# Side work moved to other slots, the softplus in single operations, and sums of a state six units behind its scan

## The edit

The state gets a ring of nine tiles in place of two times four, and the sums of a state come six tiles behind its scan in place of four: the first two blocks behind the third and fourth scan of the next unit, the third block behind the first scan of the unit after. TensorE's pieces of side work are issued two slots earlier in its order (`fill_at`). The gate moves from the end of a group's first unit into its second one, in two pairs. The three ScalarE operations of a softplus tile, one behind the other before, get a slot each, and VectorE's sum for them one slot later. The tables of slots for softplus, gate projections, scores and set-up pieces change, and with them the choice of bank. ScalarE's copies of the output rows and the scores' matmuls are cut into smaller pieces. The computation is the same.

```diff
+NH = 9
+LAG = 2
-FL_SLOT = {4 * (h + 21) + 1 + m: (tp, m) for tp, h in HALVES for m in range(4)}
+FL_SLOT = {4 * (h + 20) + m: (tp, m) for tp, h in HALVES for m in range(8)}
-D_AT = ((28, 29, 33, 34), (93, 97, 101, 105), (166, 170, 174, 178), (214, 215, 218, 219))
+D_AT = ((32, 35, 38, 41), (90, 95, 100, 105), (167, 172, 177, 182), (206, 211, 217, 222))
-Z_SLOT = {36: 4, 37: 5, 74: 6, 75: 7, 78: 8, 79: 9, 83: 10, 84: 11, 198: 12, 199: 13, 202: 14, 203: 15,
-          248: 0, 249: 1, 252: 2, 253: 3}
+Z_SLOT = {46: 4, 51: 5, 58: 6, 65: 7, 72: 8, 75: 9, 79: 10, 84: 11, 187: 12, 196: 13, 198: 14, 201: 15,
+          238: 0, 249: 1, 252: 2, 255: 3}
...
-V_SUM = {slot + 7: gi for slot, gi in D_SLOT.items()}
+V_SUM = {slot + 8: gi for slot, gi in D_SLOT.items()}
...
-        h_sb = sb("h_sb", [P, 2, GT, L])
+        h_sb = sb("h_sb", [P, NH, L])
...
-                                             h_sb[:, s % 2, i, tb * P:(tb + 1) * P], ident[:, :])
+                                             h_sb[:, (4 * S + i) % NH, tb * P:(tb + 1) * P], ident[:, :])
...
+            def fill_at(it, at):
+
+                if at + LAG < SLOTS:
+                    fill(it, at + LAG)
+                elif it.b < NB:
+                    fill(It(it.b + 1, NB), at + LAG - SLOTS)
...
-                    if not back:
-                        fill(it, 4 * s + tb)
+                    if not back:
+                        fill_at(it, 4 * s + tb)
...
             def step(it, s):                                  # VectorE
                 S, n = STEPS * it.b + s, s % 16
                 last = it.scan if s else it.scan_before
+                earlier = it.scan if s > 1 else it.scan_before
                 for i in range(GT):
                     if it.scan:
                         dve.wait_ge(exp_done, 4 * S + i + 1)
                         dve.wait_ge(mul_done, 4 * S + i + 1)
-                        if i == 0:
-                            ge(dve, hT_ready, 4 * (S - 1))
-                        nc.vector.tensor_tensor_scan(h_sb[:, s % 2, i, :], dA_ps[:, i % 2, :], dBx[:, (4 * S + i) % NX, :], 0.0,
+                        if i < 2:
+                            ge(dve, hT_ready, 4 * (S - 2 + i))
+                        nc.vector.tensor_tensor_scan(h_sb[:, (4 * S + i) % NH, :], dA_ps[:, i % 2, :], dBx[:, (4 * S + i) % NX, :], 0.0,
                                                      ALU.mult, ALU.add).then_inc(scan_done, 1)
-                    if last and by_vector(S - 1, i):
-                        accumulate(S - 1, i)
+                    if i < LAG and earlier and by_vector(S - 2, LAG + i):
+                        accumulate(S - 2, LAG + i)
+                    if i >= LAG and last and n != 1 and by_vector(S - 1, i - LAG):
+                        accumulate(S - 1, i - LAG)
+                    if i >= LAG and earlier and n == 1:
+                        for k in (2 * (i - LAG), 2 * (i - LAG) + 1):
+                            gate(it, s, k)
                     beside(it, 4 * s + i)
-                if n == 0 and last:
-                    for i in range(GT):
-                        gate(it, s, i)
...
+                if n == 1 and it.scan:
+                    for tb in range(LAG):
+                        accumulate(S - 1, tb)
...
-                if slot in A_SP:                              # ScalarE
-                    g, i = A_SP[slot]
-                    if it.scan if g < 3 else it.ahead:
-                        softplus_parts(GROUPS * it.b + g + 1, g, i)
+                for part in range(3):
+                    if slot - part in A_SP:
+                        g, i = A_SP[slot - part]
+                        if it.scan if g < 3 else it.ahead:
+                            softplus_part(GROUPS * it.b + g + 1, g, i, part)
...
-                    if i == 1 and 0 <= S - 2 < NB * STEPS and not by_vector(S - 2, TB - 1):
+                    if i == 2 and 0 <= S - 2 < NB * STEPS and not by_vector(S - 2, TB - 1):
                         scale_part(S - 2)
```

More of the change, by code:

```diff
@@ L32 @@
 T_SLOT = {4 * (h + 19) + j: (tp, j) for tp, h in HALVES for j in range(4)}
-FL_SLOT = {4 * (h + 21) + 1 + m: (tp, m) for tp, h in HALVES for m in range(4)}
+FL_SLOT = {4 * (h + 20) + m: (tp, m) for tp, h in HALVES for m in range(8)}
 W_SLOT = {4 * (h + 22) + 18 * half + 4 * k + m: (tp, half, k, m)
           for tp, h in HALVES for half in range(2) for k in range(4) for m in range(4)}
-RT_SLOT = {4 * (h + 24) + 1: tp for tp, h in HALVES}
+RT_SLOT = {4 * (h + 24) + 3: tp for tp, h in HALVES}
 LR_SLOT = {4 * (h + 26) + 18 * half: (tp, half) for tp, h in HALVES for half in range(2)}
-E1_SLOT, E2_SLOT, E3_SLOT = 4, (8, 9, 10, 11), 24
+E1_SLOT, E2_SLOT, E3_SLOT = 6, (10, 13, 16, 19), 28
 X_SLOT = {4 * (25 + c) + 3: c for c in range(16)}
 XP_SLOT = {4 * (29 + 2 * q) + m: (q, m) for q in range(8) for m in range(4)}
-BCT_SLOT = 4 * 47 + 3
-Z_SLOT = {36: 4, 37: 5, 74: 6, 75: 7, 78: 8, 79: 9, 83: 10, 84: 11, 198: 12, 199: 13, 202: 14, 203: 15,
-          248: 0, 249: 1, 252: 2, 253: 3}
-D_AT = ((28, 29, 33, 34), (93, 97, 101, 105), (166, 170, 174, 178), (214, 215, 218, 219))
+BCT_SLOT = 4 * 47 + 1
+Z_SLOT = {46: 4, 51: 5, 58: 6, 65: 7, 72: 8, 75: 9, 79: 10, 84: 11, 187: 12, 196: 13, 198: 14, 201: 15,
+          238: 0, 249: 1, 252: 2, 255: 3}
+D_AT = ((32, 35, 38, 41), (90, 95, 100, 105), (167, 172, 177, 182), (206, 211, 217, 222))
 D_SLOT = {slot: (g, i) for g in range(4) for i, slot in enumerate(D_AT[g])}
-Z_FIRST = {36: 0, 37: 1, 40: 2, 41: 3, 66: 4, 67: 5}
-FOLD_AT = {4: 2, 5: 38, 6: 62, 7: 86}
+Z_FIRST = {44: 0, 47: 1, 50: 2, 53: 3, 62: 4, 66: 5, 70: 6, 74: 7, 83: 8, 84: 9, 88: 10, 95: 11}
+FOLD_AT = {4: 2, 5: 27, 6: 52, 7: 80}
 FOLD_SLOT = {at + m: (c, m) for c, at in FOLD_AT.items() for m in range(16)}
-SUMS_SLOT = {106 + 16 * half + m: (half, m) for half in range(2) for m in range(8)}
-AG_SLOT = 138
+SUMS_SLOT = {98 + 16 * half + m: (half, m) for half in range(2) for m in range(8)}
+AG_SLOT = 128
 GATHER_AT = 40
@@ L57 @@
 A_RS = {4 * (h + 21) + 2: tp for tp, h in HALVES}
-A_FL = {4 * (h + 23) + 2: tp for tp, h in HALVES}
+A_FL = {4 * (h + 23): tp for tp, h in HALVES}
 A_EXP = {4 * (h + 24) + 1: tp for tp, h in HALVES}
-A_XM = {4 * (h + 25) + 3: tp for tp, h in HALVES}
+A_XM = {4 * (h + 26) + 1: tp for tp, h in HALVES}
 A_OUT = {4 * (h + 32): tp for tp, h in HALVES}
-A_ZS = {3: 0, 67: 1, 78: 2, 82: 3, 99: 4, 131: 5, 223: 6, 233: 7}
-A_ZS_FIRST = {48: 0, 54: 1, 78: 2, 82: 3, 99: 4, 131: 5, 223: 6, 233: 7}
+A_ZS = {3: 0, 24: 1, 67: 2, 82: 3, 100: 4, 111: 5, 225: 6, 235: 7}
+A_ZS_FIRST = {58: 0, 67: 1, 76: 2, 84: 3, 100: 4, 111: 5, 225: 6, 235: 7}
 A_TAP = {4 * (27 + c) + 1: c for c in range(16)}
@@ L73, with dt_in_x, z_in_x @@
 V_CONV = A_TAP
-V_SUM = {slot + 7: gi for slot, gi in D_SLOT.items()}
-V_E2, V_NORM, A_NORM, V_SCALE = 16, 4 * 45, 4 * 45 + 2, 4 * 47
+V_SUM = {slot + 8: gi for slot, gi in D_SLOT.items()}
+V_E2, V_NORM, A_NORM, V_SCALE = 24, 4 * 45 + 2, 4 * 46, 4 * 47 + 2
 P_E2, P_NORM = V_E2 + 5, A_NORM + 4
 P_RS = {slot + 4: tp for slot, tp in A_RS.items()}
-def dt_in_x(g, i):
-    return g == 1 or (g in (0, 3) and i % 2 == 1)
+def dt_in_x(gn, g, i):
+    return g == 1 or (i >= 2 if g == 3 and gn else g in (0, 3) and i % 2 == 1)
+def z_in_x(tile):
+    return tile in (1, 3, 5, 7, 9, 12, 14)
 def stt_count(S, tb):
@@ L130, in z_tiles @@
         if self.b == 0:
-            own = {slot: (b, tile) for slot, (b, tile) in own.items() if tile >= 6}
+            own = {slot: (b, tile) for slot, (b, tile) in own.items() if tile >= 12}
             own.update({slot: (0, tile) for slot, tile in Z_FIRST.items()})
@@ L147, in fills @@
             rows += [(slot, "x", ("FL", b - 1, tp)) for slot, (tp, m) in FL_SLOT.items() if m == 0]
-        rows += [(slot, "mx"[tile % 2], ("Z", bz, tile)) for slot, (bz, tile) in self.z_tiles().items()]
-        rows += [(slot, "mx"[dt_in_x(g, i)], ("D", 4 * b + g + 1, i)) for slot, (g, i) in D_SLOT.items()
+        rows += [(slot, "mx"[z_in_x(tile)], ("Z", bz, tile)) for slot, (bz, tile) in self.z_tiles().items()]
+        rows += [(slot, "mx"[dt_in_x(4 * b + g + 1, g, i)], ("D", 4 * b + g + 1, i)) for slot, (g, i) in D_SLOT.items()
                  if (self.scan if g < 3 else self.ahead)]
@@ L166, in orders @@
     rows += [("x", ("XP", 0)), ("m", ("B", 0))]
-    rows += [("mx"[dt_in_x(3, i)], ("D", 0, i)) for i in range(GT)]
+    rows += [("mx"[dt_in_x(0, 3, i)], ("D", 0, i)) for i in range(GT)]
     place = {("X", 0, c): c for c in range(16)}
@@ L290, in build @@
         route1 = sb("route1", [P, 4, HB])
-        chunks = [h_sb[:, :, :, :].rearrange("p a i t -> p (a i t)").rearrange("p (e d) -> p e d", e=4),
+        chunks = [h_sb[:, 0:8, :].rearrange("p i t -> p (i t)").rearrange("p (e d) -> p e d", e=4),
                   dt_sb[:, :, :, :].rearrange("p a i t -> p (a i t)").rearrange("p (e d) -> p e d", e=4),
@@ L489, in step @@
                     load_szg(it.b, g, 0)
-                if n == 2 and (it.scan if g else it.scan_before):
```

(99 more changed lines are left out.)

## The program it belongs to

```python
h = einsum('c,cbsr,cdr->bsd', probs, take(E_in, x, axis=1), W_out)        # token embedding of low rank
# selective scan on layernorm(h)
x, z = split(layernorm(h) @ in_proj_w)
xc = silu(causal_conv4(x, conv_w, conv_b))
dt_r, B, C = (rmsnorm(part) for part in x_proj(xc))
dt = softplus(dt_r @ dt_proj_w + dt_bias)
for t in range(512):
    state = exp(dt[t] * A) * state + dt[t] * B[t] * xc[t]                 # 2048 x 16 states
    ys[t] = (state * C[t]).sum(over the 16 states)
h = h + ((ys + D * xc) * silu(z)) @ out_proj_w
# dense layer with one low-rank addition chosen for each token
n = layernorm(h)
h = h + n @ W + b + n @ A[:r].T @ B[:, :r].T                              # r from (8, 16, 32, 64), by a gate
```

## Baseline

| | |
|---|---|
| median of 3 runs | 4687.5 us (4671.63 to 4695.83) |
| the profiled execution's own time | 4693.72 us |
| its span in the profile | 4691.9 us |
| TensorE matmul, busy | 3814.9 us (81%) |
| VectorE, busy | 4037.0 us (86%) |
| ScalarE, busy | 2638.6 us (56%) |
| GpSimd, busy | 3486.6 us (74%) |
| 2048 scans on VectorE | 2448.6 us, 1211 ns each |
| 1472 sums of a state block on VectorE | 1073.9 us, 730 ns each |
| 2048 exponentials on ScalarE | 1406.6 us, 689 ns each |

### Profiler output for the unedited kernel

How to read it: one execution, slowest core, us unless ns; L and a number is a source line. 1 busy time by engine, 2 the same in 40 slices (tenths; PEclk the granted TensorE clock), 3 DMA queues, 4 the chain that set the end, 5 groups by cost and what they waited for, 6 DMA issues and landing times.

```text
span 4691.9 us, 52919 instructions
## 1 busy us (share of the span) xinstructions
PE 3814.9 (81%) x15905; PEld 2194.5 (47%) x15905; DVE 4037.0 (86%) x4832; ACT 2638.6 (56%) x3902; POOL 3486.6 (74%) x2980
## 2 busy tenths in 40 slices
PE   8677668888888888888888887888788888878898
PEld 4434444454444544444444554445444444444444
DVE  2779998999999989999989999899989998999910
ACT  2556655665556655665556655566556656565500
POOL 0577788878887778877888788877788777889800
PEclk9889759999999989999899989999899998999999
DMA  4344234464445535454444535445444544545354
GB/s 169 107 139 137 84 102 144 155 194 135 156 149 167 172 120 163 149 184 145 135 156 151 186 125 168 149 160 170 132 156 153 181 137 135 171 154 166 119 167 149
DMA packets 368175, 702.74 MB, mean 150 GB/s; under 512 B 32290, under 2 KB 138930, under 8 KB 367763
## 3 DMA queue, kind: packets, MB, share of 16 engines
q1 hardware_dynamic: 226160, 434.79, 28.6%
q10 hardware_dynamic: 140194, 260.37, 17.7%
q0 software_dynamic: 1536, 4.20, 0.3%
HBM read 573.13 MB, written 126.10 MB: 149 GB/s over the span
## 4 chain that ended last, share of the span: by engine, by line
DVE 36%; PE 24%; issue 18%; POOL 13%; ACT 7%; DMA 0%; ACTq 0%; DVEq 0%; POOLq 0%; SPq 0%
DVE h_sb L1242 19%; POOL dBx L626 10%; DVE y_acc L1063 9%; PE hT_ps L740 5%; PE f_ps L791 4%; DVE cz L1126 3%; PE f_ps L825 3%; PE m_ps L890 2%; ACT dA_ps L1564 2%; PE f_ps L722 2%; POOL y_acc L559 1%; PE x_ps L890 1%; PE x_ps L812 1%; ACT sp_tmp L1310 1%; PE m_ps L766 1%
## 5 line engine op out<-in xcount | busy, mean ns | idle before, releaser
L626 POOL TENSOR_TENSOR dBx<-u_sb,b_row 128x512 f32<-128x512 f32 x2048 | 2569.4, 1274 | 656.7 <-DVE h_sb L1242 652.8
L1242 DVE TENSOR_TENSOR_SCAN h_sb<-dA_ps,dBx 128x512 f32<-128x512 f32 x2048 | 2448.6, 1211 | 152.3 <-ACT dA_ps L1564 119.0
L1564 ACT ACTIVATE dA_ps<-dt_sb,a_sb 128x512 f32<-128x512 f32 x2048 | 1406.6, 689 | 1215.1 <-DVE h_sb L1242 1193.7
L740 PE MATMUL hT_ps<-ident,h_sb 128*128 128x128 f32 x8192 | 1348.4, 293 | 594.2 <-DVE h_sb L1242 425.0
L740 PEld LDWEIGHTS hT_ps<-ident,h_sb 128*128 128x128 f32 x8192 | 1035.2, 151 | 1626.5 <-DVE h_sb L1242 726.4
L1063 DVE SCALAR_TENSOR_TENSOR y_acc<-hT_ps,c_now,y_acc 128x512 f32<-128x512 f32 x1472 | 1073.9, 730 | 131.5 <-PE hT_ps L740 125.9
L791 PE MATMUL f_ps<-w_ring,y_ring 128*128 128x512 f32 x2048 | 1062.8, 611 | 0.0
L559 POOL TENSOR_TENSOR y_acc<-y_acc,y_part 128x512 f32<-128x512 f32 x448 | 573.0, 1279 | 101.4 <-ACT y_part L1388 100.3
L825 PE MATMUL f_ps<-w_ring,h2nT 128*128 128x512 f32 x1024 | 536.0, 616 | 24.4 <-DVE res L1115 24.4
L890 PE MATMUL m_ps<-lowT,m_ring 128*128 128x512 f32 x704 | 376.6, 662 | 86.9 <-DVE cz L1129 51.6
L791 PEld LDWEIGHTS f_ps<-w_ring,y_ring 128*128 128x128 f32 x2048 | 331.2, 198 | 61.2 <-issue 61.2
(11 more groups left out here) (171 smaller groups left out, 2924.1 us busy)
## 6 DMA issues: line engine op xcount, KB each, us to landing
b_row<-b_rows ACTq DMA_DIRECT2D x512, 256.0 KB, 3.6
w_ring<-w_o SPq DMA_DIRECT2D x256, 512.0 KB, 4.2
y_ring<-y_spill SPq DMA_DIRECT2D x256, 256.0 KB, 4.7
w_ring<-w_f SPq DMA_DIRECT2D x128, 512.0 KB, 4.2
m_ring<-m_in SPq DMA_DIRECT2D x256, 128.0 KB, 3.8
u_sb<-xc_spill SPq DMA_DIRECT2D x32, 1024.0 KB, 7.4
silu_z_spill<-z_st ACTq DMA_DIRECT2D x64, 512.0 KB, 3.4
xcg<-xc_spill SPq DMA_DIRECT2D x32, 1024.0 KB, 7.8
```

The costliest lines, as they stand in the source:

```text
L626: nc.gpsimd.tensor_tensor(dBx[:, (4 * S + i) % NX, :], u_sb[:, g % 2, i, :], b_row[:, s % 4, :], ALU.mult) \
L740: mm = nc.tensor.transpose(hT_ps[:, tb % 2, i * P:(i + 1) * P], h_sb[:, s % 2, i, tb * P:(tb + 1) * P], ident[:, :])
L1242: nc.vector.tensor_tensor_scan(h_sb[:, s % 2, i, :], dA_ps[:, i % 2, :], dBx[:, (4 * S + i) % NX, :], 0.0, ALU.mult, ALU.add).then_inc(sca ...
L1564: nc.scalar.activation(dA_ps[:, i % 2, :], dt_sb[:, g % 2, i, :], ACT.Exp, scale=a_sb[:, 4 * g + i, n:n + 1]).then_inc(exp_done, 1)
```

## Forecast, written ahead of the run

VectorE, busy 476.34 of 510 us, was taken to bound the kernel. Terms 90 + 60 + 20 - 40 = 130 us off 4687.5 gave 4557; predicted 4560 us, between 4465 and 4660.

## Measured

The kernel now needs 2.8% less time.

The changed kernel took 4560.38 us (median of 4 runs, 4558.19 to 4565.06) against 4688.7 us before, a ratio of 0.9717 with a 95% interval of 0.9697 to 0.9737 (the two medians alone give 0.9726). The forecast was 4560 us.

What follows compares the result with a forecast made beforehand.

Steps and rivals of the forecast that it cites:

- About 90 us back: Sums of the state: placed later, with nine state buffers, they return about 90 of VectorE's 122.1 us waiting for transposes.
- the release of a buffer stays about as it is: State buffers: VectorE's 27.0 us wait for a release stays, because the scan after next needs the fourth transpose.
- Half of the 117.2 us, about 60: Softplus on ScalarE: single operations fit between exponentials, returning about 60 us of VectorE's wait; silu blocks are kept.
- The gate, 20 won and 40 lost: Gate: a scan between its pairs returns perhaps 20 us; sums behind it lose 1.3 us in 32 groups, 40 us.
- It can return only that engine's waits: VectorE: no operation is taken from it, so only its waits, 305.2 us between 240 and 4400 us, can be won.
- The feared way to a slower kernel: TensorE stalls on softplus banks, 1.2 us in 128 pieces, 25 us more behind gates: 4710 us; slower had chance 0.07.

## Looking back

### Why the prediction came out, and where its steps failed

The time was right, 4560 forecast and 4560.4 measured, and VectorE does bound the scan. But the part to which the forecast gave most of the gain brought next to nothing, and two grounds of its sum did not hold: that only waits of VectorE can be won, and that a wait that goes is time won in full.

- **Main cause: the moved slots.** The forecast counted 90 us, of a net 130, for the later sums and had no term for the moved slots. With the later sums alone the kernel took 0.9996 of the time before. The changed kernel with the softplus back in one piece, which differs from that one by the tables of slots (and by smaller pieces of output copies and scores), took 0.9779: about 102 us of 4688.7. The softplus in single operations adds 0.6% to that (0.9717). With the new tables and the split softplus, and the sums where they were, the kernel took 0.9763. Three moves put on the kernel before, the softplus tiles of two groups farther apart (alone 0.9892), the softplus in single operations (0.9942) and the normalising steps two slots later (0.9947), reach 0.9765, but by waits alone, where the tables also win VectorE 28 us of busy time.
- **"About 90 us back" from the sums.** As a wait this came true, 122.1 to 39.7 us in the changed kernel, and as time it did not. The step that failed is "the release of a buffer stays about as it is": with the later sums alone that wait rose from 27.0 to 77.1 us, and VectorE's waits as a whole stayed (306.6 and 318.8 us). One reason why TensorE's transposes were late is its in-order queue, which stood behind side work whose bank a softplus tile still held (91.9 us before, 115.8 with the later sums alone); more distance to the sum lets the next scan wait for the transposes instead. It is not the only reason: with the three moves these stalls fell to 8.9 us and the sums still waited for 94.7. On top of the new tables the later sums add about 0.5% (0.9763 to 0.9717), near the limit of what the runs can tell.
- **TensorE's clock, no term in the sum.** The kernel with the three moves took 113.17 us for the last 56 slots of a sequence where the granted clock was 0.86 and 102.80 where it was 1.00, with the same matmuls and VectorE as busy (102.36 and 101.72 us). So a part of VectorE's waits depends on how long TensorE stays at the lower level. The later sums alone had a lower clock than the kernel before (0.920 and 0.929 over the profiled span); how much of their gain that took is open, as is how much of the tables' gain came with a higher one (0.942 with the tables and the split alone).
- **"Half of the 117.2 us, about 60" from the split.** The wait fell by 57 us with the split alone, but the time by 27: some of it became waits for the transposes, and VectorE was busy for 14.6 us more, mostly because small operations of the normalising then fell beside GpSimd's. The other way round, undoing only the split in the changed kernel brought 35 us of wait and 22 to 29 us of time. So a wait that was taken away gave half to four fifths of its length, which the sum did not allow for.
- **The gate, 20 won and 40 lost.** The gate's wait fell by 33.6 us (38.9 to 5.3), and the sums behind it now wait 33.0 us. Both signs were right, and the pair adds up to nothing rather than to a loss of 20.
- **"It can return only that engine's waits."** VectorE's busy time fell by 28.7 us without an operation less, 22.9 of it in the scaling of B, C and dt, which the new slots put where GpSimd is idle.
- **Errors that cancelled.** Unforeseen were that busy time on the one side, and on the other 18.4 us of waits for GpSimd's product and 15.7 for the release of a state tile. That the total came out to the microsecond is chance.
- **The feared way to a slower kernel** was TensorE stalled for longer on banks that softplus tiles hold (its terms, 128 times 1.2 us and 25 us on top of 4557, would come to 4736 us if all are added, and not to 4710). With the later sums alone these stalls did grow, 91.9 to 115.8 us, and the time stayed. With the tiles moved apart, alone, they were halved, 91.9 to 41.4 us, and the time fell by 51 us; in the changed kernel they are 42.9.

Open is why the clock recovers earlier once the normalising steps come two slots later, which is where the largest part of that move's gain lies (23.6 to 20.7 us a sequence in slots 216 to 224), and which of the remaining table entries matter, since they were not tried singly.

### What to carry to other kernels

When the bounding engine waits for another that keeps its order, look for what that one stands behind: the label on a wait names the last step, not the cause. A longer distance between producer and consumer did not pay here by itself; it moved the wait to the next buffer, while other places for pieces of side work paid alone. A wait taken from an engine that has several waits in turn is not all won: here 57 us of it gave 27 us, and 35 us gave 22 to 29. And before a moved piece is given the credit, look at the busy time of small operations and at the granted clock, stretch by stretch: both changed here with the place of work that was itself the same.

### What the runs showed of the hardware

VectorE's small operations depend on what GpSimd does at that moment. The scaling of B, C and dt, three operations that read two operands from SBUF, in the kernel before (timeline; other rows left out):

```profile
2745.77 3.91 POOL L626 TENSOR_TENSOR dBx<-u_sb,b_row 128x512 f32<-128x512 f32 x3
...
2747.15 3.84 DVE L1195 TENSOR_TENSOR bc_sq<-bcn,rms 128x256 f32<-128x256 f32 x3
```

and in the changed kernel, where GpSimd was idle for 2.17 us, until 2675.11:

```profile
2673.14 0.69 DVE L1212 TENSOR_TENSOR bc_sq<-bcn,rms 128x256 f32<-128x256 f32 x3
...
2675.11 1.26 POOL L556 TENSOR_TENSOR u_sb<-u_sb,dt_sb 128x512 f32<-128x512 f32 x1 [2.17 <-DVE dt_sb L1098]
```

The same three operations took 3.84 and 0.69 us; beside GpSimd each lasted here as long as one of its products, 1.28 us. It can be longer: with the split alone the first of the three lasted 5.1 to 5.5 us in six of the eight sequences, beside GpSimd for nearly all of that time. In the changed kernel none of the 24 met GpSimd at work, and none took over 0.43 us. Over the 24 of a run this is 28.4 against 5.5 us, and with the split alone it was 37.5. Scans, which read one operand from PSUM, took 1211 and 1216 ns on average and show none of it. The Trainium skill, "SBUF — State Buffer", section "Who interferes with whom", says that a VectorE instruction with two SBUF inputs contends with a GpSimd instruction that reads SBUF; the trace agrees, 3.84 against 0.69 us.

The same work takes longer where TensorE's granted clock is low, though VectorE is the busier engine. The last 56 slots of the second and of the seventh sequence in the kernel with the three moves (length, busy PE, PEld, DVE, ACT, POOL, clock, DMA; PEld is TensorE's loading of weights):

```profile
1115.77:1228.94 113.17, 94.94 (x382) 56.23 (x382) 102.36 (x130) 66.68 (x106) 92.19 (x80) 0.86 0.45 144
3789.13:3891.93 102.80, 81.52 (x382) 47.07 (x382) 101.72 (x129) 66.99 (x106) 91.67 (x80) 1.00 0.49 158
```

TensorE was busy for 13.4 us more with as many matmuls, VectorE for 0.6, and the stretch was 10.4 us longer. Of the second to the seventh sequence three took 113.2 us and three 102.8 to 104.5.
